# Layer 1 of a four-layer fp32 network: gates and reciprocals moved ahead of the value matmuls, the causal mask put into PSUM by TensorE, and the rotary exchange of halves done by a second set of weights

**Profile.** How to read it: one execution, slowest core, us unless ns; L and a number is a source line. 1 busy time by engine, 2 the same in 40 slices (tenths; PEclk the granted TensorE clock), 3 DMA queues, 4 the chain that set the end, 5 groups by cost and what they waited for, 6 DMA issues and landing times. The chain is left out here.

```text
span 2268.1 us, 35263 instructions
## 1 busy us (share of the span) xinstructions
PE 1985.7 (88%) x12082; PEld 1640.5 (72%) x12082; DVE 1604.8 (71%) x4031; ACT 766.1 (34%) x1899; POOL 534.1 (24%) x828
## 2 busy tenths in 40 slices
PE   5849999999989899999968879898989898989897
PEld 4637878887878788787845547777777777777776
DVE  4556858585878768686865557777777777777786
ACT  2304334252434343434422223333333232323332
POOL 0012223131222222222213222222222222222222
PEclk9758879695989888888978979999999999999999
DMA  4000000000000000000030000000000000000000
GB/s 133 0 0 1 1 0 0 0 0 0 0 0 0 0 0 0 0 0 0 0 137 0 0 1 1 1 0 0 0 0 0 0 0 0 0 0 0 0 0 19
DMA packets 13534, 16.97 MB, mean 7 GB/s; under 512 B 5256, under 2 KB 11408, under 8 KB 13088
## 3 DMA queue, kind: packets, MB, share of 16 engines
q1 hardware_dynamic: 12512, 16.01, 2.2%
q10 hardware_dynamic: 960, 0.33, 0.1%
HBM read 15.29 MB, written 1.05 MB: 7 GB/s over the span
## 5 line engine op out<-in xcount | busy, mean ns | idle before, releaser
L1106 POOL TENSOR_TENSOR kk<-kk,edge 128x128 f32<-128x128 f32 x448 | 198.2, 442 | 692.9 <-PE bank L1212 689.8
L1212 PE MATMUL bank<-qp,kk 128*128 128x128 f32 x1792 | 291.7, 288 | 59.2 <-DVE qp L1057 58.9
L1212 PEld LDWEIGHTS bank<-qp,kk 128*128 128x128 f32 x1792 | 239.3, 190 | 124.0 <-DVE qp L1057 107.3
L1711 ACT ACTIVATE sc<-bank,nmax 128x256 f32<-128x256 f32 (+1 forms) x512 | 180.2, 419 | 416.9 <-DVE nmax L1589 416.9
L1051 DVE COPY_PREDICATED pT<-level,bank 128x256 f32<-128x256 uint32 x448 | 233.0, 520 | 94.6 <-PE bank L1212 87.9
L1057 DVE TENSOR_TENSOR qp<-qp,edge 64x128 f32<-64x128 f32 x896 | 274.3, 306 | 6.1
L1139 ACT ACTIVATE hm<-bank,b 128x256 f32<-128x256 f32 x256 | 121.1, 473 | 379.0 <-PE bank L1180 377.8
L1824 PEld LDWEIGHTS bank<-vv,probT 128*128 128x128 f32 x1536 | 213.2, 211 | 44.4 <-ACT probT L1696 35.7
L1824 PE MATMUL bank<-vv,probT 128*128 128x33 f32 x1536 | 215.2, 288 | 23.1 <-ACT probT L1696 22.4
L1396 POOL TENSOR_TENSOR k3T<-k3T,tk 64x512 f32<-64x512 f32 x66 | 84.0, 1273 | 329.7 <-DVE tk L1376 329.7
L1180 PE MATMUL bank<-xnT,w 128*128 128x256 f32 x512 | 153.1, 381 | 0.0
(11 more groups left out here) (341 smaller groups left out, 3707.7 us busy)
## 6 DMA issues: line engine op xcount, KB each, us to landing
w<-in_W SPq DMA_DIRECT2D x2, 2048.0 KB
wqkvg<-in_W_qkvg SPq DMA_DIRECT2D x1, 2048.0 KB
out_x<-x SPq DMA_DIRECT2D x1, 1024.0 KB, 5.1
level<-in_c_level SPq DMA_DIRECT2D x1, 896.0 KB
selk<-in_w_selk SPq DMA_DIRECT2D x1, 768.0 KB, 5.0
wink<-in_w_wink SPq DMA_DIRECT2D x1, 768.0 KB, 6.6
wdq<-in_w_dq SPq DMA_DIRECT2D x1, 576.0 KB, 5.4
up<-in_up2T SPq DMA_DIRECT2D x1, 512.0 KB, 4.0
```

Of the source, the lines that this page charges most:

```text
L1106: pool.tensor_tensor(k, k, two[:, :, 1:2].broadcast_to([P, S // (2 * h), h]), ALU.mult).then_inc(sem("keyed"), 1)
L1212: mm = pe.matmul(ps[:, t * P:(t + 1) * P], kk[:, s, t * P:(t + 1) * P], q, start=True, stop=True)
L1711: ins = act.activation(sc[:, i % 3, h * kn:(h + 1) * kn], ps[:, h * kn:(h + 1) * kn], ACT.Exp, bias=nmax[:, i % 3, h:h + 1])
```

**Old kernel.**

- time, median of 3 runs: 2250.56 us (2250.52 to 2263.45)
- the profiled execution: 2270.01 us, span 2268.1 us
- TensorE matmul busy: 1985.7 us (88%)
- TensorE weight load busy: 1640.5 us (72%)
- VectorE busy: 1604.8 us (71%)
- ScalarE busy: 766.1 us (34%)
- GpSimd busy: 534.1 us (24%)
- last write of a batch element in layer 1, first and last: 300.4 and 1149.4 us

**Task.**

```python
q = concat([nq @ w_dq_nope, rope(nq @ w_dq_rope)])          # 32 + 64 wide, 16 heads
gate = softmax((x @ w_gate).mean(axis=1))                   # (B, 3)
k1 = concat([ckv @ w_dk_nope, rope((x @ w_krope) / 16)]);  v1 = ckv @ w_dv
idx = sort(top_k(x @ w_imp, 32));  sel = x[idx]
ks = concat([sel @ w_selk (nope), rope(sel @ w_selk (rope))]);  vs = sel @ w_selv
kw = concat([x @ w_wink (nope), rope(x @ w_wink (rope))]);      vw = x @ w_winv
a1 = attn(q, k1, v1, causal);  a2 = attn(q, ks, vs);  a3 = attn(q, kw, vw, causal)
out = (g[0] * a1 + g[1] * a2 + g[2] * a3) @ w_proj
# rope: [x1, x2] -> [x1 * cos - x2 * sin, x1 * sin + x2 * cos]
```

**Change tried.** The weights of the rotated parts of queries and keys are loaded a second time with their halves exchanged, so that each projection has two further matmuls of 64 output columns and VectorE multiplies whole tiles by cosine and by sine without moving halves. Heads alternate between two layouts of their 128 rows: even heads have the rotated part in rows 0 to 63, odd heads in rows 64 to 127, so that the two further matmuls of a pair write rows 0 to 63 and 64 to 127 of one PSUM tile; the shared keys are kept in both layouts. The causal mask becomes a bf16 matmul of the identity with the mask, which starts each masked score tile, and the scores accumulate on it. The row sums come from the exponential's own accumulator, VectorE takes the reciprocal, and GpSimd multiplies the probabilities by it before they are transposed. The gate of each element is worked out during the element before and multiplied into the values when ScalarE copies them, so all three branches accumulate in one PSUM tile. The values matmul has its operands exchanged: V of one head is the stationary operand (32 columns, one quarter of the array's columns), and the result comes out transposed, so the merges, the branch sums and the output transposes go. Transposes and values of a unit are issued one step later than before, and there are four instead of three score buffers.

```diff
                 def turned(dve, g, i):
...
-                    tmp, dst, n = (tk, k3T, QK) if kind[0] == "k" else (tq, qT, P)
-                    ins = dve.tensor_tensor(dst[:, g % 2, h:h + 2, :], ps[0:n], bc(cosT[0:n], 2), ALU.mult)
-                    for a in range(2):
-
-                        ins = dve.tensor_tensor(tmp[half(1 - a), h:h + 2, :], ps[half(a)], bc(sinT[half(a)], 2), ALU.mult)
-                    ins.then_inc(sem("turned"), 1)
-
-                def project(pe, g, i):
+                    tmp, dst = (tk, k3T) if kind == "k" else (tq, qT)
+                    dve.tensor_tensor(dst[:, g % 2, h:h + 2, :], ps, cos2, ALU.mult).then_inc(sem("scaled"), 1)
+                    dve.tensor_tensor(tmp[:, i % 2, :], bank[7][:, 0:S], sinR[:], ALU.mult).then_inc(sem("turned"), 1)
+
+                def project(pe, g, i, p):
 
                     kind, h = PIECES[i]
                     h += g % G1 * HG
+                    wt, wr, src = (wink, winkr, xnT[:]) if kind == "k" else (wdq, wdqr, ccT[0:QL, :])
+                    if p:
+                        pe.wait_ge(sem("scaled"), p)
                     for n in range(2):
-                        o = bank[1][:, n * S:(n + 1) * S]
-                        if kind == "k":
-                            mm = pe.matmul(o[0:QK, :], wink[:, (h + n) * QK:(h + n + 1) * QK], xnT[:], start=True, stop=True)
-                        else:
-                            mm = pe.matmul(o, wdq[:, (h + n) * P:(h + n + 1) * P], ccT[0:QL, :], start=True, stop=True)
+                        pe.matmul(bank[1][:, n * S:(n + 1) * S], wt[:, (h + n) * P:(h + n + 1) * P], src, start=True, stop=True)
+                    if p:
+                        pe.wait_ge(sem("turned"), p)
+                    for n in range(2):
+                        mm = pe.matmul(bank[7][n * ROPE:(n + 1) * ROPE, 0:S], wr[:, (h + n) * ROPE:(h + n + 1) * ROPE], src, start=True, stop=True)
                     mm.then_inc(sem("piece_ps"), 1)
 
                 def add_turned(pool, g, i, done):
 
                     kind, h = PIECES[i]
                     tmp, dst = (tk, k3T) if kind == "k" else (tq, qT)
-                    to = dst[0:ROPE, g % 2, h:h + 2]
-                    pool.tensor_tensor(to, to, tmp[:, h:h + 2], ALU.add).then_inc(sem(kind + "_added"), 1)
+                    for a in range(2):
+                        r = slice(a * ROPE, (a + 1) * ROPE)
+                        to = dst[r, g % 2, h + a]
+                        ins = pool.tensor_tensor(to, to, tmp[r, i % 2], ALU.add)
+                        if a == 0:
+                            ins.then_inc(sem(kind + "_even"), 1)
+                            pool.wait_ge(sem(kind + "_even"), done)
+                    ins.then_inc(sem(kind + "_added"), 1)
                     pool.wait_ge(sem(kind + "_added"), done)
...
-                def merge(dve, link, g, t):
-
-                    u = g * NG + (4 if t == 0 else 6)
-                    n = g * T + t
-                    dve.wait_ge(sem("pv"), u + 1)
-                    o = outs(t)
-                    if n:
-                        dve.wait_ge(sem("merged"), n)
-                    link(dve.reciprocal(rr[:], o[:, :, :, VH]))
-                    link(dve.tensor_tensor(rr[:], rr[:], gate[:, 3, :].unsqueeze(2).broadcast_to([P, 3, HG]), ALU.mult))
-                    if g:
-                        dve.wait_ge(sem("summed"), n - T + 1)
-                    dve.tensor_tensor(oo[:, t], o[:, :, :, 0:VH], rr[:].unsqueeze(3).broadcast_to([P, 3, HG, VH]), ALU.mult).then_inc(sem("merged"), 1)
...
+                def weights(dve, link, u):
+
+                    n, k, hn = u % RS, UNITS[u][1], heads_of(u)
+                    dve.wait_ge(sem("prob"), u + 1)
+                    if k == 2:
+                        link(dve.tensor_reduce(rsum[:, n, 0:hn], sc[:, n, 0:S].rearrange("p (n k) -> p n k", k=KEEP), X, ALU.add))
+                    if u >= RS:
+                        dve.wait_ge(sem("weighted"), u - RS + 1)
+                    dve.reciprocal(rr[:, n, 0:hn], rsum[:, n, 0:hn]).then_inc(sem("weights"), 1)
+
+                def weigh(pool, u):
+
+                    n, hn, wide = u % RS, heads_of(u), width_of(u)
+                    pool.wait_ge(sem("weights"), u + 1)
+                    p = sc[:, n, 0:wide].rearrange("p (h k) -> p h k", h=hn)
+                    pool.tensor_tensor(p, p, rr[:, n, 0:hn].unsqueeze(2).broadcast_to([P, hn, wide // hn]), ALU.mult).then_inc(sem("weighted"), 1)
...
-                            if i >= 3:
-
-                                dve.wait_ge(sem("probT_ps"), i - 2)
+                            if i >= RS:
+
+                                dve.wait_ge(sem("probT_ps"), i - RS + 1)
                             if k < 2:
                                 hn = HG if t == 0 else 2
 
-                                diag = ps[:].rearrange("p (h k) -> p h k", h=hn)[:, :, t * P:(t + 1) * P]
-                                link(dve.tensor_tensor(diag, diag, bc(cst["negmask"][:], hn), ALU.add))
-                                dve.tensor_reduce(nmax[:, i % 3, 0:hn], ps[:].rearrange("p (h k) -> p h k", h=hn), X, ALU.max,
+                                dve.tensor_reduce(nmax[:, i % RS, 0:hn], ps[:].rearrange("p (h k) -> p h k", h=hn), X, ALU.max,
                                                   negate=True).then_inc(sem("shift"), 1)
                             else:
                                 s2 = ps[:, 0:S].rearrange("p (n k) -> p n k", k=KEEP)
-                                link(dve.tensor_reduce(nmax[:, i % 3, :], s2, X, ALU.max))
-                                dve.tensor_tensor(sc[:, i % 3, 0:S].rearrange("p (n k) -> p n k", k=KEEP), s2,
-                                                  nmax[:, i % 3, :].unsqueeze(2).broadcast_to([P, T * HG, KEEP]), ALU.subtract).then_inc(sem("shift"), 1)
+                                link(dve.tensor_reduce(nmax[:, i % RS, :], s2, X, ALU.max))
+                                dve.tensor_tensor(sc[:, i % RS, 0:S].rearrange("p (n k) -> p n k", k=KEEP), s2,
+                                                  nmax[:, i % RS, :].unsqueeze(2).broadcast_to([P, T * HG, KEEP]), ALU.subtract).then_inc(sem("shift"), 1)
+                        if 1 <= i < NU + 1:
+                            weights(dve, link, i - 1)
...
+                        if 1 <= i < NU + 1:
+                            weigh(pool, i - 1)
...
-                        if i in MERGE_AT:
-                            g, t = MERGE_AT[i]
-                            pool.wait_ge(sem("merged"), g * T + t + 1)
-                            a = oo[:, t].rearrange("p a h v -> p a (h v)")
-                            link(pool.tensor_tensor(a[:, 0], a[:, 0], a[:, 1], ALU.add))
-                            if g >= 2:
-                                pool.wait_ge(sem("otT_ps"), g - 1)
-                            pool.tensor_tensor(ot[:, g % 2, t], a[:, 0], a[:, 2], ALU.add).then_inc(sem("summed"), 1)
-                            pool.wait_ge(sem("summed"), g * T + t + 1)
...
+                        act.activation(vv[:, k, t, :, :], bank[0][:].rearrange("p (h v) -> p h v", h=NH), ACT.Copy,
+                                       scale=gate_now[:, BRANCH[k]:BRANCH[k] + 1]).then_inc(sem("values"), 1)
...
+                    def evacuate(g):
+
+                        act.wait_ge(sem("pv"), (g + 1) * NG)
+                        act.activation(otT[:, g, :], out_ps(g), ACT.Copy).then_inc(sem("otT"), 1)
...
-                                    ins = act.activation(sc[:, i % 3, h * kn:(h + 1) * kn], ps[:, h * kn:(h + 1) * kn], ACT.Exp, bias=nmax[:, i % 3, h:h + 1])
+                                    ins = act.activation(sc[:, i % RS, h * kn:(h + 1) * kn], ps[:, h * kn:(h + 1) * kn], ACT.Exp, bias=nmax[:, i % RS, h:h + 1],
+                                                         accum_out=rsum[:, i % RS, h:h + 1])
...
-                            for n in range(HG if t == 0 else 2):
+                            hn = HG if t == 0 else 2
+                            diag = ps[:].rearrange("p (h k) -> p h k", h=hn)[:, :, t * P:(t + 1) * P]
+                            pe.matmul(diag, ident_b[:], bc(negmask_b[:], hn), start=True, stop=False, skip_group_check=True)
+                            for n in range(hn):
                                 o = n * kn
                                 n += h
                                 if k == 0:
-                                    mm = pe.matmul(ps[:, o:o + kn], qT[:, s, n, t * P:(t + 1) * P], k1T[:, 0:kn], start=True, stop=True)
+                                    mm = pe.matmul(ps[:, o:o + kn], qT[:, s, n, t * P:(t + 1) * P], k1T[:, n % 2, 0:kn], start=False, stop=True, skip_group_check=True)
                                 else:
-                                    mm = pe.matmul(ps[:, o:o + kn], qT[0:QK, s, n, t * P:(t + 1) * P], k3T[:, s, n, 0:kn], start=True, stop=True)
```

(122 more changed lines are left out.)

194 lines of the change are left out of this document (98 added, 96 removed).

**After the run.** New time over old: 0.966, so faster.

The kernel after takes 2175.66 us (2170.69 to 2182.61) against 2250.54 us: a ratio of 0.966 with a 95% interval of 0.9622 to 0.9699, about 75 us less.

A forecast was written before the change was run, and what follows sets the result against it. Layer 1 was taken as bound by nearly full TensorE and VectorE. Work +6, gaps -4 and clock -7 made -5 us an element, -40 over eight: 2210 us, 8 times in 10 between 2120 and 2310.

The forecast's parts named there:

- TensorE and VectorE were both nearly full: Layer 1, undisturbed stretch: TensorE busy 9.63 of 10 us, VectorE 9.62.
- TensorE stood still wherever VectorE came late: Layer 1: idle 0.87 us before a group's first scores and 2.11 us once near an element's end.
- TensorE's work: Layer 1: projections +10, masks +4, values -6, output transposes and their waits -2; +6 us an element.
- The added pair of half-width projections: Layer 1: 16 added pairs of 256-column matmuls an element, overlapping, 0.6 us a pair, +10 us.
- The masks: Layer 1: 24 mask matmuls an element, one pass of bf16, an estimated +4 us.
- The values: Layer 1: 24 units of about 0.9 us an element write separate quarters and overlap, -6 us.
- The strongest way to the other side: Layer 1: switches eat the overlap, values save nothing, clock unchanged; +14 an element less 4, about 2330 us; no separate chance.
- 16 + 4 - 2: Layer 1, us an element: 16 second projection pairs at full 1 us, masks +4, output transposes and waits -2.
- TensorE's gaps: Layer 1: VectorE's late moments go, and with them most of TensorE's gaps, -4 us an element.
- The clock: Layer 1: fewer stretches at granted clock 0.50, -7 us an element.
- the 2.11 us gap: Layer 1, near an element's end: clock fell to 0.50 behind it; such a 30 us stretch costs 15.

**Why the prediction was right, and which term was too small.**

The forecast was 2210 us with a range of 2120 to 2310 and a chance of 0.55 for faster by over 1%; measured were 2175.66 us after 2250.54. Direction and range held; the gain was 75 us where 40 were forecast.

**The main cause is VectorE's load.** The forecast said that in layer 1 TensorE and VectorE were both nearly full, that TensorE stood still wherever VectorE came late, and that the change would take those moments away. Two mirrored runs show it. With VectorE's mask additions and a third of its rotation left out of the kernel before, and every other engine's program as it was, the time fell from 2252.28 to 2158.51 us. With operations given to VectorE in the kernel after that bring it back to 617 us in seven elements (620 before), and all the rest of the change kept, the time was 2255.08 us, ratio to before 1.001 (0.9989 to 1.0031). So the relief is enough for the gain, and without it the rest of the change gains nothing. The operations of both runs stand between a unit's scores and its exponential, or in a rotation that TensorE waits for, so the two runs do not tell VectorE's total load from its delay in these chains.

**How it became time.** Over seven elements of the profiled executions, 849.0 us became 759.0. TensorE's idle time fell from 55.4 to 35.5 us, its time at the lower clock from about 221 to about 30 us. If the slow stretches were all busy they held about 110 and 15 us of work at full clock's pace, so the clock gave 95 us and the idle time 20, and about 25 us of added work at full clock took some back: 95 + 20 - 25 = 90. Not all of the clock's rise comes from VectorE: the lighter VectorE alone took the kernel before from 221 to 121 us at the lower clock, and filling VectorE again took the kernel after from 30 only to 66, with idle time (85 us) taking back most of the gain. How much of the rise belongs to which part of the change is not shown.

**TensorE's work, forecast +6 us an element, was about +3.6** (25 us in seven, within some 6). Its terms held where they can be read alone. The added pair of half-width projections, whose two matmuls write different halves of the rows, was forecast at 0.6 us and takes 0.58; the full-width pair ahead of it takes 0.96 instead of 0.86 to 0.92, so a pair costs 0.62 to 0.68 us, 10 to 11 us an element, against the 10 forecast. The masks are 0.12 us for 256 columns and 0.22 for 512, 3.7 us an element against 4. The values went from 0.81 us or a little more to 0.56 (two heads) and 0.36 (four heads): at least 16 x 0.25 + 8 x 0.45 = 7.6 us saved, against 6. The strongest way to the other side was that the narrow matmuls give no overlap; these times refute it. (The forecast put that case at +14 us an element before the gaps; its own terms, 16 + 4 - 2, make +18, or about 2362 us and not 2330.) The Trainium skill says of packing, in "TensorE: Matmul & The Clock Gate", Part 3 (Packing small matmuls), that matmuls whose outputs start at different 32-row strips run concurrently, with 2.38 times the speed for three of them. The trace agrees that they overlap: four value matmuls of the same shape take 0.36 us when they write four strips and 0.56 us when they write two. The Trainium skill's page "TensorEngine Tiling (Array Packing)", Key Properties, says that a change of the tiling mode drains TensorE. The 0.04 to 0.10 us by which a full pair is longer ahead of a narrow one would fit that; no run here tests it.

**TensorE's gaps, forecast -4 us an element, were -2.8** (19.9 us in seven).

**The clock, forecast -7 us an element, was about -13 in the profiled executions: this is the term that was too small.** The profiled execution of before was 20 us longer than the median; from the 75 us of the timed runs the term comes out at about -10 (75 - 8 x 2.8 + 8 x 3.6 = 81 us for eight). The forecast counted the slow stretch behind the 2.11 us gap in the last third of an element and left out the boundary between elements. There the kernel before waited for the last merge and its transposes (0.97 and 0.47 us) and then for the loop (1.57 us), and each element began with some 10 to 14 us at the lower clock. Read in shorter stretches, these starts hold about 83 us at the lower clock in the seven elements, the stretches behind the 2.11 us gap about 129, and 17 lie elsewhere. The change takes the merges and output transposes away, and then six of the seven loops in between start at full clock. With an idle time of about 1.65 us put back at the end of each element, in front of the last output matmuls, the kernel after took 2224.19 us: 48.5 us lost, of which the idle times themselves are 13. An idle time of about 1.65 us inside the element, about where the old gap had been, cost 50 us, again 13 of them itself. These are prices of a gap in the kernel after, not measured shares of the gain: 35 and 37 us beyond their own length, beside some 81 us for the clock in the timed runs.

**What did not hold: that the lower clock goes with the one gap of 2.11 us.** The forecast priced that gap and the slow stretch behind it. With the scalings that caused it moved to GpSimd, the kernel before gained only 16 us; the gap was gone, and another of 2.50 us, again behind VectorE, stood 10 to 20 us later in five of eight elements. With the mask alone moved to TensorE it gained 16 us too, and waits of 1.14 and 2.00 us were left. The two small reliefs gave 16 us each, and the relief by some 22 us an element, a quarter of VectorE's work, gave 94, and the longest wait for VectorE's rotation left was 0.84 us. At what load between them the long waits end was not tried.

**What stays open.** Whether an idle time costs itself or also the clock. With VectorE filled in the kernel after, TensorE idled 85 us in seven elements, more than ever, but spent only 66 at the lower clock; 1.51 us of idle in the last third left the clock at 1.00 there, while an idle time of 1.68 us put in at about the same place of the kernel after was followed by 10 us at a mean of 0.56. In the kernel after itself the clock fell during the idle 1.52 us near the end of an element, or within 1.5 us of it, in five of eight elements, and not in the other three. These runs do not say what tells the cases apart. Nor was it tried how much of the gain the deeper pipeline and the fourth score buffer carry beside a lighter VectorE.

**What to carry to other kernels.**

When two engines are both nearly full, cost the change on both: here TensorE was given more work, and the kernel became faster because VectorE got less. Here removing one late moment of a nearly full engine mostly moved the wait (16 us gained), and taking a quarter of its work away gave 94 us, so look where the next wait will stand. And price an idle time of TensorE by a run that puts one in: here about 1.65 us cost 6 us, at the end of a loop's body as well as inside it, so look at the loop's boundary as closely as at its body.

**What the runs showed of the hardware that was not expected.**

- The lower clock can outlast its occasion by far. In the kernel before, TensorE was busy for 20.00 of the 20 us from 400 to 420 us, and the clock stayed at 0.50 from 393 to 441 us, about 48 us up to and over the end of the element; so it was in three of the eight elements, while in the later five the same gap of 2.11 us was followed by 7 to 14 us at 0.50.
- Taking the row sums from the exponential's own accumulator is not free: each of the 512 exponentials of layer 1 has a read of the accumulator behind it, 103.6 us on ScalarE, an engine that had the room. From the kernel after's page (line, engine, operation, shape, count, then busy us and mean ns):

```profile
L1786 ACT ACTIVATION_READ_ACCUMULATOR sc<-bank,nmax 128x1 f32 x512 | 103.6, 202 | 0.0
```

- GpSimd multiplied a tile of 128 x 512 by a value per row and head in 1.05 us, less than the 1.26 us that it took in the kernel before to add two tiles of 64 x 512.
